# GpSimd's order in the state-space stage: decay product ahead of inverse root and bias addition

## The edit

Two lines of GpSimd's program move. The bias addition waits for the load of its row tile, where it waited for the normalised rows of the same tile; and in the step, the block of the decay product goes ahead of `head`, which makes inverse root and bias addition.

```diff
             def head(s, d):
                 pool.wait_ge(var_ready, s.t(d + 1))
                 pool.tensor_tensor(rstd[...], ve[...], mhalf[:, :], ALU.pow).then_inc(rstd_ready, 1)
                 if s.live(d - 6):
                     pool.wait_ge(result_ready, s.t(d - 5))
-                pool.wait_ge(xn_ready, s.t(d + 1))
+                pool.wait_ge(h_loaded[s.slot(d, 3)], 16 * (s.lap(d, 3) + 1))
                 pool.tensor_tensor(hb[...], h[...], orow[:, :], ALU.add).then_inc(hb_ready, 1)
...
             def step(s):
-                if s.live(2):
-                    head(s, 2)
                 if s.live(0):
                     p = s.slot(0, 2)
                     pool.wait_ge(decay_ready, s.t(1))
                     pool.wait_ge(xdt_ready, s.t(1))
                     if s.live(-1):
                         pool.wait_ge(kv_ready, s.t())
                     pool.tensor_tensor(heads(xw[:, :]), heads(xdt[:, p, :]), wide(dec[:, p, 1, :]), ALU.mult).then_inc(xw_ready, 1)
+                if s.live(2):
+                    head(s, 2)
                 if s.live(1):
                     scans(s, 1)
```

## The program it belongs to

```python
dt = softplus(x @ dt_w.T + dt_b);  dA = dt * A
L = exp(segsum(dA));  xdt = x * dt[..., None]
Y_diag = einsum('bclhn,bcshn,bhcls,bcshp->bclhp', Cc, Bc, L, xdt)
decay_states = exp(A_cumsum[..., -1:] - A_cumsum)
states = einsum('bclhn,bhcl,bclhp->bchpn', Bc, decay_states, xdt)
# running states over the chunks of a sequence give Y_off
Y = Y_diag + Y_off + D * x
return Y @ out_w.T + out_b      # the layer's input h is added to it
```

## Where the time went without the edit

| engine | busy us | share of span |
|---|---|---|
| TensorE | 3127.5 | 82% |
| VectorE | 2086.4 | 55% |
| ScalarE | 1410.9 | 37% |
| GpSimd | 1370.3 | 36% |

### One profiled run, no edit

One profiled execution on the slowest core, in us unless ns is written; L12 is line 12 of the kernel. 1 busy time (PEld: TensorE's weight loads), 2 busy tenths in 40 slices (PEclk: granted clock), 3 DMA queues, 4 the chain that ended last, 5 costly groups with the idle time before them and its releaser, 6 DMA issues. The chain is left out here.

```text
span 3803.5 us, 67882 instructions
## 1 busy us (share of the span) xinstructions
PE 3127.5 (82%) x23303; PEld 1869.6 (49%) x23304; DVE 2086.4 (55%) x4189; ACT 1410.9 (37%) x2567; POOL 1370.3 (36%) x1502
## 2 busy tenths in 40 slices
PE   4548888887887885999999599999999557379899
PEld 1535444444454552444444266666666457334444
DVE  8944444344434445999998366656664665612222
ACT  5543333233323332777777433333332531011111
POOL 0013434333333332666666111111111011766565
PEclk6868999889988897999999799999999555689999
DMA  8750000000000002111110211111110456245455
GB/s 287 212 177 21 23 21 23 21 23 23 21 20 23 20 15 107 40 41 41 39 42 32 90 37 49 51 51 51 51 34 26 134 166 228 104 150 197 165 194 173
DMA packets 152678, 306.46 MB, mean 81 GB/s; under 512 B 27899, under 2 KB 47996, under 8 KB 150336
## 3 DMA queue, kind: packets, MB, share of 16 engines
q1 hardware_dynamic: 109544, 178.32, 14.2%
q0 software_dynamic: 25664, 82.99, 6.6%
q10 hardware_dynamic: 17248, 41.95, 3.3%
HBM read 185.61 MB, written 121.24 MB: 81 GB/s over the span
## 5 line engine op out<-in xcount | busy, mean ns | idle before, releaser
L2698 PE MATMUL exp_ps<-expert_weights,exp_xT 128*128 x880 | 399.2, 597 | 1.6 <-ACT exp_xT L2650 1.6
L1148 POOL TENSOR_TENSOR ffn_val<-ffn_val,ffn_gate 128x512 f32<-128x512 f32 x192 | 244.0, 1271 | 195.0 <-DVE ffn_val L1263 169.3
L639 POOL TENSOR_TENSOR ssd_dA_steps<-ssd_dA,ssd_causal 128x2048 f32<-128x2048 f32 x48 | 187.7, 3910 | 340.7 <-DVE ssd_dA L766 340.7
L936 PEld LDWEIGHTS ssd_ps<-ssd_x_dt,ssd_mixing_matrix 64*64 64x64 f32 x6144 | 210.1, 139 | 168.3 <-issue 168.3
L1854 PE MATMUL att_ps<-att_x_parts,att_qkv_ternary 128*128 128x384 bf16 x1536 | 276.2, 331 | 2.8 <-DVE att_x_parts L1715 2.5
L2672 DVE SCALAR_TENSOR_TENSOR exp_result<-exp_ps,gates_of_places,exp_row_pair 128x512 f32<-128x512 f32 x110 | 82.6, 751 | 348.7 <-PE exp_ps L2698 348.7
L927 PE MATMUL ssd_ps<-ssd_out_wT,ssd_YT 128*128 128x512 f32 x384 | 253.2, 749 | 0.9 <-ACT ssd_YT L718 0.7
L2650 ACT ACTIVATE exp_xT<-exp_ps 128x512 f32<-128x512 f32 x110 | 65.7, 597 | 481.6 <-PE exp_ps L2688 481.6
L2698 PEld LDWEIGHTS exp_ps<-expert_weights,exp_xT 128*128 128x128 f32 x880 | 159.6, 191 | 161.3 <-issue 161.3
L936 PE MATMUL ssd_ps<-ssd_x_dt,ssd_mixing_matrix 64*64 64x16 f32 x6144 | 238.0, 211 | 0.0
L899 PE MATMUL ssd_ps<-ssd_dA_steps,ssd_strictly_later 128*128 128x512 f32 x384 | 205.8, 684 | 17.3 <-issue 17.0
(11 more groups left out here) (384 smaller groups left out, 6669.5 us busy)
## 6 DMA issues: line engine op xcount, KB each, us to landing
ssd_h<-h SPq DMA_DIRECT2D x48, 256.0 KB, 2.6
h<-ssd_result SPq DMA_DIRECT2D x48, 256.0 KB, 2.0
ffn_h<-h SPq DMA_DIRECT2D x48, 256.0 KB, 2.6
h<-ffn_result SPq DMA_DIRECT2D x48, 256.0 KB, 2.0
att_h<-h SPq DMA_DIRECT2D x16, 768.0 KB, 6.1
att_h_again<-h SPq DMA_DIRECT2D x16, 768.0 KB, 4.9
first_rows<-att_result SPq DMA_DIRECT2D x48, 256.0 KB, 2.0
rt_h<-first_rows SPq DMA_DIRECT2D x48, 256.0 KB, 3.7
```

The lines of the kernel that those rows point to most:

```text
L639: pool.tensor_tensor(R[:, :, :], dA[:, p, :].unsqueeze(2).broadcast_to([P, HEADS, CH]), spread(u01[:, :], 1, HEADS), ALU.mult).then_inc(R_ ...
L936: last = pe.matmul(PY[r, HD * hh:HD * hh + HD], M[r, hh, :], xdt[r, p, HD * hh:HD * hh + HD], start=True, stop=True)
L1148: tt(vp[:, s.slot(0, 2), c], vp[:, s.slot(0, 2), c], gp[:, c], ALU.mult).then_inc(product_ready, 1)
L2698: last = pe.matmul(Y[s.slot()][:, :], xT[:, s.slot(0, 2), k, :], wall[:, k, bass.ds(e, 1), :].rearrange("p a n -> p (a n)"), start=(k == 0 ...
```

## Forecast, written ahead of the run

The prediction took TensorE to set the time of the state-space stage, standing still once per tile for the decay product. Its terms, 3810 - 181 - 30 + 20 = 3619, were stated as 3615 us, range 3565 to 3655.

## Timing with the edit

Change in run time: -6.0%.

The kernel with the change takes 3585.45 us (median of 4 runs, 3565.68 to 3593.34) against 3810.61 us before (again 4 runs): a ratio of 0.9401, 95% interval 0.9346 to 0.9455. The profiled execution took 3565.68 us (span 3563.9 us), with a mean granted TensorE clock of 0.903 where it was 0.881.

The account below looks back on a forecast made before the run.

Parts of the forecast that it names:

- Main cause: State-space stage: TensorE's wait for GpSimd's decay product before the state product, 180.9 us in all, nearly wholly goes: -181 us.
- The chain moves forward as a whole: Each step: projection, step sizes, 2048-element product and segment matmuls move forward together; inverse root and normalisation hardly move.
- The clock, -30 us: TensorE's state passes after the gap: some drops to 0.53 granted for 3.5 us should go, -30 us.
- The contention, +20 us: Bias addition beside VectorE's mixing products: the fourth can end up to 0.6 us late where TensorE waits, +20 us.
- The rival: TensorE without pauses is granted less: at clock 0.75 a tile lasts 24.3 us, 3865 us; slower by over 1% 0.03.

## Looking back

### Why the prediction was right in its direction and cause, and wrong in two sizes

**Main cause: shown.** TensorE sets the time of the state-space stage, and in every tile it stood still for 3.93 us in front of the state product, 180.9 us in all, because GpSimd's decay product stood behind a bias addition that waited for rows which VectorE normalises late in the step. With the change this idle time is zero, and a step at full clock takes 19.18 us instead of 22.10. With the order alone changed, and the bias addition still waiting for the normalised rows, the kernel took 3533.59 us: 279 us under the kernel before, more than the 225 us of the whole change. The forecast of 181 us for this term holds.

**The chain moves forward as a whole: held.** It was said that projection, step sizes and GpSimd's 2048-element product move with TensorE, and that the inverse root is hardly moved. In the steps shown the inverse root started 0.08 us after the variance in both kernels. TensorE's own work in a step is 18.17 us in both kernels, and with the order alone the step is 18.17 us long: no other wait came up behind the pause.

**The clock, -30 us: the term was mis-sized.** The forecast read one pause with 0.53 granted in the 3.5 us behind it, and priced the clock well below one such stretch in each tile. That is the first of two steps that failed: in 44 of the 48 tiles the clock granted in the 3.5 us behind the pause, from the start of the state product, was 0.50 to 0.70. After the change it was 1.00 in all 48, and so it was with the pause filled. Of the 47 steps before the change 31 lasted 23.7 or 23.8 us, and a step at full clock 22.1; 1.65 us more in each of 47 steps would be 78 us. When three needless matmuls filled most of the pause, and the state product started no earlier in its step, the kernel took 3695.42 us instead of 3812.57, and the stage, from the first state product to the last, 1083.5 instead of 1160.8: 77 us of clock, with 0.96 granted instead of 0.89. With the order alone changed the stage took 898.9 us, 262 less; without the 180.9 us of the pause this leaves 81 us for the clock. The medians leave 98 us (279 less 181). The bound stood in the profile: 1160.4 us from first state product to last are 24.7 us for each of 47 steps, 2.6 us or 122 us in all above a step at full clock. About 17 us of it are not clock: five turns of the loop, in front of which TensorE idles some 3.4 us in either kernel. The Trainium skill's page "TensorE: Matmul & The Clock Gate", section "HAM oscillation — how this bites in real kernels", describes a kernel in which a wait in every tile sends the array back to half its clock and each tile pays for it anew; this trace agrees, with 0.93 granted in the common step before the change and 1.00 in the step shown after it.

**The contention, +20 us: the term was mis-sized.** The forecast let the bias addition alone run beside VectorE's mixing products, and put the fourth up to 0.6 us late. In the step after the change the bias addition ran from 891.86 to 893.47 us and the product of D and the rows, which had moved up behind it, from 893.43 to 894.93. The third mixing product started at 892.60 and ended some 0.6 us after the first of the two, the fourth ended at 895.48, 0.55 us after the second: each took 1.4 to 1.5 us instead of 0.69, and TensorE waited 1.01 us. The second step that failed is that only one neighbour was counted, where the whole of GpSimd's row behind it moves up. Putting the old wait back, with the new order kept, brought the mixing products to 695 ns and the kernel from 3585.45 to 3533.59 us: the term is about +52 us by the medians, and 47 us by the wait of 1.01 us in 47 steps. In the profiled executions the stage differs by 28 us alone (926.9 and 898.9), but there the kernel with both parts had its fastest run and 0.98 granted, the other its slowest and 0.96. The Trainium skill's page "SBUF — State Buffer", section "Summary: rules for kernel authors", says that when a VectorE instruction has two SBUF inputs while a GpSimd instruction reads SBUF, the second one to issue waits until the first is done; the ends of the two mixing products, each a good half microsecond behind a GpSimd product, agree.

By the medians the sizes are -181, -98 and +52 us. That they add up to -227 us, against 225 measured, proves nothing, as the last two are differences of the same times; what bears them out are the 77 us of clock in the stage with the pause filled, and the 38.5 us that TensorE idles for the mixing products after the change. The two mis-sized terms have opposite signs, so the forecast of 3615 us missed by only 30: in part that was luck.

The rival, a TensorE without pauses that is granted less, did not come: the stage had 0.98 after the change, and 0.96 with the order alone, where no regular pause is left, against 0.89 before. Its price of 3865 us doesn't come out of the rows either: 24.3 us in each tile is no more than the 24.7 us of the mean step before, so at a clock of 0.75 the time would have stayed about where it was. What stays open is which of the two GpSimd products costs how much of the new wait, as neither was tried by itself, and the 19 us behind the stage with the pause filled.

### What to carry to other kernels

In an in-order engine, price a wait by what stands behind it, not by its own consumer: here a bias addition that nobody needed soon held back the product that the bottleneck needed. Price a regular pause of TensorE as its length plus the clock behind it, and read the second from many steps and not from one: the common step less a step at full clock, here 23.75 less 22.10 us. When an operation is released earlier, look up what it will then run beside, and its followers too: the earlier wait alone took 3595.41 us, the new order alone 3533.59, and both together 3585.45.

### What had not been expected of the hardware

Needless work made the kernel faster: six more passes of 512 columns in every step, and 117 us less. A pause of 3.93 us in every step went with a granted clock of 0.89 in the stage. A pause of 1.40 us, with the bias addition's wait alone moved, went with 0.96, and so did one of 1.35 us, with the rest of it filled by needless matmuls. The order alone, with no regular pause left, had 0.96 as well, and in the 3.5 us behind each of the short pauses 1.00 was granted: in these executions they cost no clock. GpSimd pays in the contention as well: the product of D and the rows took 1445 ns in the mean after the change, and 1052 before.
